# The second expert product turned round, and its routing chain reordered

**Trace summary.** One profiled execution on the slowest core, in us unless ns is written; L12 is line 12 of the kernel. 1 busy time (PEld: TensorE's weight loads), 2 busy tenths in 40 slices (PEclk: granted clock), 3 DMA queues, 4 the chain that ended last, 5 costly groups with the idle time before them and its releaser, 6 DMA issues.

```text
span 284.2 us, 5960 instructions
## 1 busy us (share of the span) xinstructions
PE 260.0 (91%) x1555; PEld 230.3 (81%) x1555; DVE 237.0 (83%) x818; ACT 185.0 (65%) x429; POOL 142.8 (50%) x230
## 2 busy tenths in 40 slices
PE   5899999999984899999988799999999999999970
PEld 3788888888872799999966599999989898989850
DVE  3988999999688389999874525689999999999985
ACT  1259898888722115757785779988878787878400
POOL 2376776767546025654660605455555555555421
PEclk9999999999998699999999889999999999999997
DMA  5993000000000000000000000011111111111122
GB/s 152 356 365 130 0 0 0 0 0 1 1 2 0 1 0 2 0 0 0 0 0 3 0 1 2 0 37 38 37 37 37 37 37 37 37 37 37 43 68 74
DMA packets 10092, 11.43 MB, mean 40 GB/s; under 512 B 856, under 2 KB 9696, under 8 KB 9824
## 3 DMA queue, kind: packets, MB, share of 16 engines
q1 hardware_dynamic: 10080, 11.29, 11.8%
HBM read 7.10 MB, written 4.19 MB: 40 GB/s over the span
## 4 chain that ended last, share of the span: by engine, by line
PE 49%; DVE 31%; issue 8%; POOL 4%; DVEq 3%; ACT 3%; DMA 1%; POOLq 0%; SPq 0%; ACTq 0%
PE psum L867 43%; DVE z L288 5%; DVE stats L276 5%; PE psum L1006 3%; DVE x_sb L817 2%; DVE mean_var L282 2%; DVE q_low L857 2%; POOL rstd L254 2%; PE psum L957 2%; DVE act_q L610 2%; DVE gathered L838 1%; DVE attn L622 1%; DVE yT L827 1%; DMA edges_col_i<-in_edges_col 1%; DVE attn L682 1%
## 5 line engine op out<-in xcount | busy, mean ns | idle before, releaser
L523 ACT ACTIVATE hT<-psum,b_sel 128x256 f32<-128x256 f32 x128 | 50.6, 488 | 22.1 <-PE psum L867 21.6
L867 PE MATMUL psum<-hT,gathered 128*128 128x256 f32 x256 | 60.3, 379 | 0.0
L867 PE MATMUL psum<-z_hi,w_sel 128*128 128x256 f32 x256 | 57.7, 310 | 0.1
L254 POOL TENSOR_TENSOR rstd<-var_eps,minus_half 128x4 f32<-128x4 f32 x48 | 49.8, 1037 | 3.8
L867 PEld LDWEIGHTS psum<-hT,gathered 128*128 128x128 f32 x256 | 46.3, 190 | 5.0
L867 PEld LDWEIGHTS psum<-z_hi,w_sel 128*128 128x128 f32 x256 | 42.9, 195 | 1.1 <-issue 0.3
L838 DVE TENSOR_SCALAR gathered<-w_sb,weight_bc 128x256 f32 x64 | 36.8, 633 | 1.4 <-DVE b_mix L804 0.8
L502 ACT CAST w_sel<-w_parts 128x512 fp32r x64 | 37.1, 649 | 0.4 <-issue 0.4
L867 PE MATMUL psum<-z_lo,w_sel 128*128 128x256 f32 x128 | 36.8, 288 | 0.0
L252 POOL TENSOR_TENSOR var_eps<-mean_var,ln_eps 128x4 f32<-128x4 f32 x48 | 9.7, 201 | 48.3 <-DVE mean_var L282 48.3
L867 PE MATMUL psum<-spread,av 128*128 128x256 f32 x128 | 31.8, 395 | 1.3 <-DVE av L714 1.3
(11 more groups left out here) (138 smaller groups left out, 487.7 us busy)
## 6 DMA issues: line engine op xcount, KB each, us to landing
x_sb<-in_x SPq DMA_DIRECT2D x8, 512.0 KB, 8.7
out_y<-x_sb SPq DMA_DIRECT2D x16, 256.0 KB, 2.1
hT<-in_w SPq DMA_DIRECT2D x1, 1024.0 KB, 7.0
w_sb<-in_w SPq DMA_DIRECT2D x1, 1024.0 KB, 9.0
adj_sb<-in_adj SPq DMA_DIRECT2D x1, 256.0 KB, 5.7
nets_sb<-in_nets SPq DMA_DIRECT2D x1, 192.0 KB, 3.8
edges_row_i<-in_edges_row SPq DMA_DIRECT2D x1, 128.0 KB, 2.6
a_sb<-in_a_row SPq DMA_DIRECT2D x1, 64.0 KB, 5.5
```

The costliest lines, as they stand in the source:

```text
L254: nc.gpsimd.tensor_tensor(cut(rstd, s, T), cut(var_eps, s, T), minus_half[:, :], ALU.pow).then_inc(scale_ready, 1)
L523: last = nc.scalar.activation(cut(hT, ((s * G + g) * TOP + k) * FC + c, N), banks[2 * g + k][:, c * N:(c + 1) * N], ACT.Gelu, bias=b1_sel[ ...
L867: return nc.tensor.matmul(out_, lhsT, rhs, start=start, stop=stop)
```

**Old kernel.**

| what | us |
|---|---|
| time, median of 3 runs (285.16 to 287.62) | 287.34 |
| span of the profiled execution | 284.2 |
| last small routing product ends, first hidden product starts | 161.98 |
| one expert turn on TensorE while it alone sets the pace: products 6.29, transposes 0.44 | 6.73 |
| of 64 us of the expert stage (200 to 264): TensorE busy | 63.28 |
| the same for VectorE | 61.52 |
| the same for ScalarE | 51.49 |
| the same for GpSimd | 34.29 |
| load of 1 MB from HBM to all partitions, issue to landing | 7.0 |

**Reference program.**

```python
logits = mean(xn, axis=1) @ Wr + br              # [32, 8], xn = x of the layer before
w = softmax(logits)
load = w.sum(axis=0) * 256
w = softmax(w * where(load > capacity, capacity / load, 1))
top_w, top_i = top_k(w, 2);  top_w = softmax(top_w)
h = gelu(xn @ W1[e] + b1[e])                     # 128 -> 256
y = h @ W2[e] + b2[e]                            # 256 -> 128
out = layer_norm(sum_k top_w[k] * y[top_i[k]] + xn, gamma, beta)
x = xn + out
```

**Change tried.** The gelu output hT becomes the stationary operand of the second product and W2 the moving one, read in place at an offset from a register of TensorE. The result has nodes on its partitions, one half bank for each expert. VectorE weighs the two halves and adds u (`weigh`); the sum, its centring and the final rows all read the same bank. Scaling W2, adding to uT and transposing back are gone. u is kept for all pairs, and GpSimd adds b2 to it; the mixed b2 rows are written to HBM and read back broadcast to all partitions (16 KB for each). The small prologue of TensorE, `mix_routes`, stands behind the first hidden product.

The routing chain picks the two experts from the scaled weights, without the second softmax before it, and sends the offsets first. The two weights come later, from a Tanh on ScalarE. Besides, the low part of W1 is made in 16 pieces instead of one, the split of uT for the first two pairs comes earlier, several scratch tiles share memory, and TensorE's loop of the second part is unrolled.

```diff
+            sp.wait_ge(routing_steps, RT_B2)
+            sp.dma_start(b2_hbm, b2_rows[:]).then_inc(b2_stored, 16)
+            sp.wait_ge(b2_stored, 16)
+            sp.dma_start(b2_bc[:], b2_hbm.rearrange("b d -> (b d)").partition_broadcast(P)).then_inc(b2_in, 16)
...
+                    if isinstance(n, int) and n == 0:
+                        pool.wait_ge(b2_in, 16)
...
+                    nc.gpsimd.tensor_tensor(u_pair, u_pair, b2_pair.unsqueeze(2).to_broadcast([P, G, C, D]),
+                                            ALU.add).then_inc(u_b2_ready, 1)
...
+            act.wait_ge(routing_steps, RT_DIFF)
+            nc.scalar.activation(small[:, 9:10], small[:, 8:9], ACT.Tanh).then_inc(routing_exps, 1)
...
-            softmax(3, 8, col(7), 2)
-            chain(nc.vector.max(col(11), col(10)), routing_steps, rt)
...
+            chain(nc.vector.max(col(11), col(7)), routing_steps, rt)
+            chain(nc.vector.max_index(top_i[:], col(11), col(7)), routing_steps, rt, False)
...
+            def weigh(n, g, s, k):
+
+                src = banks[4 + 2 * s + g][:, k * C * D:(k + 1) * C * D]
+                part = cut(part_sum, g, C * D)
+                nc.vector.scalar_tensor_tensor(
+                    out=part if k == 0 else src, in0=src, scalar=cut(weight_bc, n, G * TOP, g * TOP + k, 1),
+                    in1=cut(u, n, T * D, g * C * D, C * D) if k == 0 else part,
+                    op0=ALU.mult, op1=ALU.add).then_inc(part_ready if k == 0 else sum_ready, 1)
...
             def turn(i, r):
...
+                before = (i - 1, (r + 1) % 2)
                 if live(i):
...
-                    for m in range(G * TOP):
-                        g, k = m // TOP, m % TOP
-                        if live(i - 2) and m == G * TOP - 1:
-                            dve.wait_ge(sum_turned, i - 2 + 1)
-                        last = nc.vector.tensor_scalar(
-                            cut(w2_sel, r * G * TOP + m, FC * D), w2_sb[:, bass.ds(offsets[m], EW)],
-                            cut(weight_bc, i, G * 2 * TOP, g * 2 * TOP + k, 1), None, ALU.mult)
...
+                    dve.wait_ge(ffn_ready, G * i + 1)
+                    dve.wait_ge(u_b2_ready, i + 1)
+                    weigh(i, 0, r, 0)
+                if live(i - 1):
+                    scaled_rows(*before, (0, 1) if live(i) else range(T))
+                if live(i):
+                    dve.wait_ge(part_ready, G * i + 1)
+                    weigh(i, 0, r, 1)
+                    dve.wait_ge(ffn_ready, G * i + 2)
+                    weigh(i, 1, r, 0)
+                    dve.wait_ge(sum_ready, G * i + 1)
+                    graph_stats(r, 0)
+                    dve.wait_ge(part_ready, G * i + 2)
+                    weigh(i, 1, r, 1)
+                    if live(i - 1):
+                        scaled_rows(*before, (2,))
+                    dve.wait_ge(sum_ready, G * i + 2)
+                    graph_stats(r, 1).then_inc(stats_ready, 1)
+                    dve.wait_ge(stats_ready, 2 * NP + i + 1)
+                    if live(i - 1):
+                        scaled_rows(*before, (3,))
                     means(r)
...
             def turn(i, r):
+                if live(i - 1):
+                    offsets = load_offsets(TENSOR, (i - 1) * G)
...
-                    if live(i - 2) and g == 0:
-                        turned_back(i - 2, r)
                     if live(i - 1):
                         n, s = i - 1, (r + 1) % 2
...
+                        if not isinstance(n, int) or n >= 2:
+                            pe.wait_ge(result_ready, n - 1)
                         pe.wait_ge(gelu_ready, G * n + g + 1)
                         for k in range(TOP):
-                            for c in range(FC):
-                                m = (s * G + g) * TOP + k
-                                last = mm(banks[4 + s][:, g * N:(g + 1) * N], cut(w2_sel, m * FC + c, D),
-                                          cut(hT, m * FC + c, N), k == 0 and c == 0,
-                                          k == TOP - 1 and c == FC - 1)
...
+                            for j in range(C):
+                                for c in range(FC):
+                                    m = (s * G + g) * TOP + k
+                                    last = mm(banks[4 + 2 * s + g][:, (k * C + j) * D:(k * C + j + 1) * D],
+                                              cut(hT, m * FC + c, N, j * P, P),
+                                              w2_sb[:, bass.ds(offsets[g * TOP + k] + c * D, D)],
+                                              c == 0, c == FC - 1)
+                        last.then_inc(ffn_ready, 1)
+                if isinstance(i, int) and i == 0:
+                    mix_routes()
```

More of the change, by code:

```diff
@@ L124, in gnn_moe_program @@
         shift = sb("shift", [P, 2 * T])
-        z = sb("z", [P, 2 * T * D])
         z_hi = sb("z_hi", [P, 2 * T * D], f32r)
         z_lo = sb("z_lo", [P, 2 * T * D], f32r)
[L128 to L131, removed]
+        u = sb("u", [P, B * N // P * D])
+        gathered = u[:, 0:2 * G * 2 * E]
+        weighed = u[:, 2048:2048 + 2 * T * D]
+        q_low = u[:, 3072:3072 + 2 * G * E]
+        before = u[:, 4096:4096 + K * E]
+        key_row = u[:, 4608:4608 + E]
+        b2_bc = sb("b2_bc", [P, B * D])
+        z = b2_bc[:, 0:2 * T * D]
+        act_q = b2_bc[:, 1024:1024 + 2 * G * E]
+        av = b2_bc[:, 2048:2048 + 2 * G * K * D]
+        yT = b2_bc[:, 3072:3072 + 2 * G * N]
         target_hot, adj_pick = av[:, 0:K * N], av[:, K * N:2 * K * N]
-        yT = sb("yT", [P, 2 * G * N])
-        u = sb("u", [P, 2 * T * D])
-        weighed = u
         logits_e = sb("logits_e", [P, K * ROWS])
[L139 to L142, removed]
+        part_sum = sb("part_sum", [P, T * D])
+        scan, at_last = part_sum[0:ROWS, 0:E], part_sum[0:ROWS, E:2 * E]
+        seg_max = u[0:ROWS, 5120:5120 + E]
+        shifted = u[0:ROWS, 5376:5376 + E]
         expo = sb("expo", [ROWS, E])
@@ L209, in gnn_moe_program @@
             sem(n) for n in ("routing_steps", "routing_products", "routing_exps"))
[L211 to L214, removed]
+        uT_hi_ready, uT_lo_ready, x_beta_ready, w1_chosen, u_b2_ready = (
+            sem(n) for n in ("uT_hi_ready", "uT_lo_ready", "x_beta_ready", "w1_chosen", "u_b2_ready"))
+        hidden_ready, gelu_ready, ffn_ready, part_ready, sum_ready = (
+            sem(n) for n in ("hidden_ready", "gelu_ready", "ffn_ready", "part_ready", "sum_ready"))
+        b2_stored, b2_in = (sem(n) for n in ("b2_stored", "b2_in"))
         centred_ready, result_ready, result_stored = (
             sem(n) for n in ("centred_ready", "result_ready", "result_stored"))
+        b2_hbm = nc.dram_tensor("b2_hbm", [B, D], f32, kind="Internal").ap()
         block = ctx.enter_context(nc.Block())
@@ L393, in turn, with split_low @@
                 layer_norm_shift(pool, n, s, NP, shift2_ready)
+                nc.gpsimd.tensor_tensor(w1_parts[:, bass.ds(n * W1_CUT + X * EW, W1_CUT)],
+                                        w1_sb[:, bass.ds(n * W1_CUT, W1_CUT)],
+                                        w1_parts[:, bass.ds(n * W1_CUT, W1_CUT)].bitcast(f32),
+                                        ALU.subtract).then_inc(w1_lo_ready, 1)
             turns(pool, 0, turn)
+            def split_low(n, s):
+                pool.wait_ge(uT_hi_ready, n + 1)
+                nc.gpsimd.tensor_tensor(cut(uT_lo, s, G * N), cut(uT_sb, n, G * N),
+                                        cut(uT_hi, s, G * N).bitcast(f32), ALU.subtract).then_inc(uT_lo_ready, 1)
+            for n in range(2):
+                split_low(n, n)
             pool.wait_ge(params_in, PARAMS)
+            pool.wait_ge(routing_steps, RT_B1)
             def turn(i, r):
[L400 to L403, removed]
+                if live(i) and not (isinstance(i, int) and i < 2):
+                    split_low(i, r)
                 if live(i - 3):
@@ L472, in turn @@
                     act.wait_ge(shift2_ready, n + 1)
-                    if isinstance(i, int) and i >= NP:
-                        act.wait_ge(u_turned, n - 1)
                     for c in range(C):
                         t = C + c
-                        last = nc.scalar.activation(cut(u, s * T + t, D), cut(x_sb, n, T * D, t * D, D),
+                        last = nc.scalar.activation(cut(u, n, T * D, t * D, D), cut(x_sb, n, T * D, t * D, D),
                                                     ACT.Identity, bias=cut(shift, s, T, t, 1),
@@ L480, in turn @@
                     last.then_inc(u_act_ready, 1)
[L481 to L491, removed]
+                if isinstance(i, int) and i - NP in (0, 1):
+                    act.wait_ge(uT_ready, i - NP + 1)
+                    split_u(i - NP, i - NP)
             def split_u(n, s):
                 nc.scalar.copy(cut(uT_hi, s, G * N), cut(uT_sb, n, G * N)).then_inc(uT_hi_ready, 1)
+            turns(act, 8, turn)
+            act.wait_ge(routing_steps, RT_MAX)
```

(168 more changed lines are left out.)

62 lines of the change are left out of this document (22 added, 40 removed).

**Predicted.** VectorE set the pace before; afterwards a TensorE-VectorE ring would. Turns +8 to +14 us, routing some 4 us earlier, end 1 to 2 us less, b2 wait some 3 us: +4 to +13 us, 296 us, range 286 to 304.

**Effect.** Change in run time: +7.4%.

The changed kernel takes 307.67 us (median of 4 runs, 306.7 to 308.58), the kernel before 286.5 us (median of 4 runs beside it): 1.0741 times as long, interval 1.0695 to 1.0788. The forecast was 296 us, range 286 to 304. It was slower, as forecast, and by over twice as much: 21 us in place of 9.5.

The account below looks back on a forecast made before the run.

Parts of the forecast that it names:

- The ring: Expert stage: TensorE idles 1.0 to 1.4 us each turn awaiting VectorE's rows; 13 turns give +8 to +14 us.
- The start: Before the steady turns: first hidden product some 4 us earlier by shorter routing, first turns waiting some 3 us for b2.
- The gain of 4 us: Routing: the shorter chain brings the first hidden product some 4 us earlier.
- The wait for b2: First turns: they wait some 3 us for b2 rows, whose way through HBM and back takes about 10 us.
- The end: End of the kernel: it loses 1 to 2 us.
- The product itself: TensorE's second product: 16 pieces of 128 columns for a graph make 1.78 us, against 1.54 us before.
- The strongest way to the other side: Expert stage: VectorE's waits overlap better, a pair costs 6.9 us, time 283 us; faster by over 1% got 0.15.

**Why the prediction was right in its direction and wrong in its size.**

The main cause of the slowdown is a ring between TensorE and VectorE that the change closes. The sums stay in the four PSUM banks of the second product. The second product of pair n waits for the final rows of pair n-2, and VectorE issues the last of these rows behind the last second product of the turn before. TensorE waited 20.0 us for them in 14 waits; with all four rows of a pair written ahead of VectorE's wait for that product, where the change writes two ahead of it and two behind, all 14 waits were gone, a turn fell from 8.03 to 6.43 us, and the kernel took 282.47 us in place of 307.67.

**The ring: right in place, and in size at the upper end of the forecast.** The forecast was that TensorE would stand for 1.0 to 1.4 us in each turn and that a turn would take 7.6 to 8.1 us, for +8 to +14 us over 13 turns. Measured: 1.35 us, 8.03 us and +14.0 us. It was read from the order of VectorE's instructions in the diff and from the durations of their like: the tail behind the last product (two weighted sums, four statistics, two rows) took 2.43 us by the trace, against the 2.6 assumed. The size owes something to luck: by busy time a pair was put at 6.8 us, and 6.8 plus 1.0 to 1.4 is 7.8 to 8.2, a little above the 7.6 to 8.1 that were written; measured, a turn without the wait is 6.43 us, and the ring adds 1.60. Busy time alone said the opposite: VectorE lost a tenth of its work and TensorE kept its own.

**The start: this step failed.** The prediction said that the shorter routing chain "brings the first hidden product some 4 us earlier" and that the first turns wait "some 3 us" for the b2 rows, together a gain of 1 us between the router's product and the second product of pair 2. Measured: a loss of 9.8 us. Both terms were wrong.

- The gain of 4 us did not come. The chain on VectorE did get shorter, but TensorE works through its own list: eight filler products, whose results nobody uses, stand ahead of the small product that yields the experts' offsets, and VectorE waited 3.30 us for it. The first hidden product began 11.14 us after the router's product (the first small product of the routing), against 10.45 before. With three fillers it began 6.63 us after it, 3.8 us earlier than before, and the kernel took 304.38 us. So the shorter chain was worth nearly the 4 us, and TensorE's fillers took them back: 1.6 us by their number, and 2.9 us because TensorE's granted clock was 0.71 of full speed over them in that one execution; with eight fillers at the full clock, in another run's trace, the first hidden product began after 8.25 us.
- The wait for b2 was priced at 3 us, with nothing standing behind it. The round trip itself was no dearer than forecast, 8.8 us from the issue of the store to the end of GpSimd's wait, against about 10. But GpSimd waits in program order, and behind its wait for the b2 rows lay the low part of uT of pair 2, which has nothing to do with b2. Its operand was ready at 168.96 us, and GpSimd began it at 177.25. TensorE stood for 5.99 us, and then ran two products at granted clocks of 0.50 and 0.58, which cost another 2.3 us (2.72 and 2.85 us against 1.52 and 1.71). Broadcasting other rows early, so that b2's term was left out, took 6.4 us off this stretch, and 5.0 us off the whole kernel once the ring was open (277.46 against 282.47 us).

**The end: off, but small.** 1 to 2 us were expected of the shorter ending; the last stretch is 12.1 us in both kernels. From the end of the last second product to the end of the span it is 8.3 us against 8.5 before. The sum itself was slightly off: its terms make +5 to +12 us, not the +4 to +13 written, with the same middle. Against that middle of +8.5 us the spans of the two kernels differ by 22.5, 14.0 us more; 10.8 of these are the start's, 3.0 the ring's and 1.5 the end's. Ahead of the router's product the changed kernel gained 1.2 us that were not in the forecast, and their cause stays open.

**The product itself: right.** Sixteen pieces of 128 columns were priced at 1.78 us for a graph and took 1.71 us, register offsets included. The strongest way to the other side, VectorE's waits overlapping better (a turn of 6.9 us, 283 us in all), did not happen by itself; the moved rows show that it was within reach, with 6.43 us and 282.47 us. That this lies so near 283 is luck: the loss at the start was still in it, and the turn was shorter than 6.9.

The Trainium skill's page "Perfetto Trace Analysis", section "Identifying the Most-Contended Engine", says to optimize the engine with the highest occupancy first, and to judge TensorE by its useful work and its weight loads, not by its busy time. By weight loads VectorE led before the change, with 83% of the span against 81%, and the change did take work off it: VectorE went from 237.0 to 213.2 us of busy time and the kernel got slower. The section "Optimization Strategy" there says to look at the gaps of the saturated engine and for the semaphore behind them, and that equal gaps repeated can mean that buffers ran out. The trace agrees with the first half: 14 waits, 20.0 us, one releaser. A further buffer was not needed; writing two of the four rows earlier was enough.

**What to carry to other kernels.**

When a result is kept in the buffer that the next product needs, find the last reader in its engine's order, and ask which event lets that reader start. If this event is the product just before, the two engines take turns, and no busy time shows it; move the readers of the old buffer ahead of the wait for the new one. Ahead of a wait for a slow transfer, list what else stands behind it on that engine, and price the pause with the slower clock that may follow it.

**What the runs showed of the hardware that was not expected.**

The kernel in which the final rows were written earlier has one VectorE instruction on a single column for each pair, and both of its inputs lie in SBUF. It took 0.80 to 1.04 us in the first 13 pairs and 0.22 us in the last three. In the 13, GpSimd was at an operation that reads SBUF, as in the first two lines here; at 262.92 it stood idle:

```profile
211.09 1.26 POOL L410 TENSOR_TENSOR z_lo<-v_sb,z_hi 128x512 fp32r<-128x512 f32 x1 [0.98 <-ACT z_hi L509]
211.51 0.87 DVE L897 SCALAR_TENSOR_TENSOR shift<-ones 128x1 f32<-128x1 f32 x1
...
262.92 0.22 DVE L897 SCALAR_TENSOR_TENSOR shift<-ones 128x1 f32<-128x1 f32 x1
```

The one at 211.51 ends at 212.38, 0.03 us behind GpSimd's. A weighted sum, with one of its two inputs in PSUM, took 0.48 us at 208.84 beside another GpSimd operation that reads SBUF, and 0.47 us at 261.88 with GpSimd idle. The Trainium skill's page "SBUF — State Buffer", section "Who interferes with whom", says that a VectorE instruction with two SBUF inputs contends with a GpSimd instruction that reads SBUF, and one with a single such input does not; this trace agrees. The clock of the same fillers differed between executions, 0.71 in one and 1.00 in another from 150 us on, and moved the first hidden product by 2.9 us (11.14 against 8.25 us after the router's product).
